# From the experts to the last stage: keys and values computed ahead of the gather, loads counted apart, additions spread

## The edit

It does the following.

- **PE:** the first two of the four key groups of the first sequence go ahead of `folded(E - 1)`, the other two behind it; then come both groups of the sequence's values, which no longer wait for exponentials. The last rows' transposes and product (`lasts`) move from ahead of `head(0)` to between `head(0)` and `cross(0)`, without a wait for `wC_in`.
- **DVE:** the buffers are cleared without the wait for `y_stored`. The bias of the values of the first sequence is added in `head(0)`. The bias of the last rows' product comes after `queries()`. The additions for tiles 1 to 7 are spread over the empty `t` places of tile 0.
- **ACT:** the copy of the last rows moves likewise; the wait for `wC_in` goes to the end of `cross(0)`.
- **SP:** the value and query weights and `bv` count on a semaphore of their own, `wV_in`. Both first contexts and `bv` are issued ahead of `wqkv1` and `ow`, and the last rows of the context before the wait for `y_stored`. The wait for `moe_added` with `fw1` and `fw2` goes behind `tile_c(0)`.
- `bv_sb` is placed where it is free earlier, and a gap of eight words is put in for that.

```
-            if after_head is not None:
-                after_head()
-            interleave(PLAN_C, c=cross(0, True), h=head(1))
+            beside = {} if after_head is None else after_head()
+            interleave(PLAN_C, c=cross(0, True), h=head(1), **beside)
...
-            load_c(wC_in, (WvT_sb, rows(WvT)), (WqT_sb, rows(WqT)), (WoT_sb, rows(WoT)))
+            load_c(wV_in, (WvT_sb, rows(WvT)), (WqT_sb, rows(WqT)))
+            load_c(wC_in, (WoT_sb, rows(WoT)))
             sp.wait_ge(y_ps, ST * (E - 1))
-            load_c(wC_in, (wqkv1_sb, rows(wqkv1T)), (ow_sb, rows(owT)))
...
             load_ctxc(0, 0)
+            load_c(wV_in, (bv_sb, bv.partition_broadcast(P)))
+            load_ctxc(1, 1)
+            load_c(wC_in, (wqkv1_sb, rows(wqkv1T)), (ow_sb, rows(owT)))
+            sp.wait_ge(y_ps, ST * E)
+            sp.dma_start(clast[0:B, :], ctx[:, S - 1:S, :].rearrange("b s d -> b (s d)")).then_inc(clast_in, 16)
             for s in range(2):
                 sp.wait_ge(y_stored[s], 16 * (E // 2))
-            sp.dma_start(clast[0:B, :], ctx[:, S - 1:S, :].rearrange("b s d -> b (s d)")).then_inc(clast_in, 16)
-            load_ctxc(1, 1)
-            load_c(wC_in, (bv_sb, bv.partition_broadcast(P)), (bo_sb, bo.partition_broadcast(P)),
+            load_c(wC_in, (bo_sb, bo.partition_broadcast(P)),
...
-            sp.wait_ge(moe_added, 2 * NT)
-            load_c(wF_in, (fw1_sb, rows(fw1T)), (fw2_sb, rows(fw2T)))
...
             tile_c(0, True)
+            sp.wait_ge(moe_added, 2 * NT)
+            load_c(wF_in, (fw1_sb, rows(fw1T)), (fw2_sb, rows(fw2T)))
...
             run(keys_out(0))
-            act.wait_ge(clT_ps, 1)
-            act.activation(clastT, ps[:, 5, 0:KD * B].rearrange("p (k b) -> p k b", k=KD), ACT.Copy).then_inc(clT_rdy, 1)
-            act.wait_ge(wC_in, 16 * WC)
-            phase_c(act, head, cross, tail, None, None)
+
+            def lasts_turned():
+                act.wait_ge(clT_ps, 1)
+                act.activation(clastT, ps[:, 5, 0:KD * B].rearrange("p (k b) -> p k b", k=KD), ACT.Copy
+                               ).then_inc(clT_rdy, 1)
+                return {}
+
+            phase_c(act, head, cross, tail, None, None, lasts_turned)
...
             dve.wait_ge(y_ps, ST * E)
-            for s in range(2):
-                dve.wait_ge(y_stored[s], 16 * (E // 2))
             step(dve.memset(PTd, 0.0))
...
                 layer_norm(0, tile_of(x_sb, i), xn, NT + i, xn_rdy[0])
                 yield
+                if isinstance(i, int) and i == 0:
+                    values_out(0, 0, 0)
+                    values_out(0, 0, 1)
                 yield
...
+            def values_out(i, b, n):
+                dve.wait_ge(v_ps, v_before(i, b) + (n + 1))
+                TT(v_c[:, n, :], ps[:, bV(n), :], bv_sb, ALU.add).then_inc(v_ev, 1)
...
             def other_tiles():
-                queries()
+                yield
                 dve.wait_ge(gathered, 32 * (NT - 1))
                 for i in range(1, NT):
-                    add_experts(i)
+                    for k in range(2):
+                        add_expert(i, k)
+                        if (i, k) not in ((1, 0), (NT - 1, 1)):
+                            yield
                 dve.wait_ge(wC_in, 16 * WC)
+                yield
+
+            def first_tile():
+                queries()
+                dve.wait_ge(vlast_ps, 1)
+                TT(vlast_all[0:B, :], ps[0:B, 7, :], bv_sb[0:B, :], ALU.add).then_inc(vlast_rdy, 1)
+                return {"t": other_tiles()}

             dve.wait_ge(wK_in, 16 * WK)
-            dve.wait_ge(vlast_ps, 1)
-            TT(vlast_all[0:B, :], ps[0:B, 6, :], bv_sb[0:B, :], ALU.add).then_inc(vlast_rdy, 1)
-            phase_c(dve, head, cross, tail, my, 43, other_tiles)
+            dve.wait_ge(wV_in, 16 * WV)
+            phase_c(dve, head, cross, tail, my, 43, first_tile)
...
-            folded(E - 1)
...
+                    opening = isinstance(i, int) and i == 0 and b == 0
+                    if opening:
                         pe.wait_ge(Qbd_rdy, 1)
                         pe.wait_ge(k_ev, KD)
+                        pe.wait_ge(v_ev, NV)
...
+                        if not opening:
+                            pe.wait_ge(exp_c, HG * bb + (n + 1))
+                            values(n, s)
...
+            def lasts():
+                pe.wait_ge(clast_in, 16)
+                for k in range(KD):
+                    ins = pe.transpose(ps[:, 5, k * B:(k + 1) * B], clast[0:B, chunk(k)], id_sb[0:B, 0:B])
+                ins.then_inc(clT_ps, 1)
+                pe.wait_ge(clT_rdy, 1)
+                group(ps[0:B, 7, :], [(clastT[:, k, :], WvT_sb[:, k, :]) for k in range(KD)], vlast_ps)
+                return {}
+
             pe.wait_ge(wK_in, 16 * WK)
-            run(keys(0, 0, None))
...
+            first_keys = keys(0, 0, None)
+            next(first_keys)
+            folded(E - 1)
+            run(first_keys)
+            pe.wait_ge(wV_in, 16 * WV)
+            for n in range(NV):
+                pe.wait_ge(k_ev, n + 1)
+                values(n, 0)
+            phase_c(pe, head, cross, tail, None, None, lasts)
```

More of the change, by code:

```diff
@@ L187, in perceiver_kernel @@
         W = Region(work_off, work_size)
-        h0, xe0, xe1, h1 = W.take(ST, HB, HB * T), W.take(D), W.take(D), W.take(ST, HB, HB * T)
+        h0, xe0, xe1, _, h1 = (W.take(ST, HB, HB * T), W.take(D), W.take(D), W.take(2 * KD),
+                               W.take(ST, HB, HB * T))
         hT, xe_sb = [h0, h1], [xe0, xe1]
@@ L208, in perceiver_kernel @@
         ctxT_c = W.take(KD, 2 * S)
+        bv_sb = W.take(D)
         PTd = W.take(H, P)
         Qbd1 = PTd.rearrange("p (b g) t -> p b g t", b=NB)
-        bv_sb, bo_sb, ob_sb, fb2_sb, fbias_sb = (W.take(D) for _ in range(5))
+        bo_sb, ob_sb, fb2_sb, fbias_sb = (W.take(D) for _ in range(4))
         decay_sb = W.take(H, T)
@@ L260, in perceiver_kernel @@
         b1_ps = sem("b1_ps")
-        gathered, gathered0, moe_added, wK_in, wF_in = (sem(n) for n in ("gathered", "gathered0", "moe_added", "wK_in", "wF_in"))
+        gathered, gathered0, moe_added, wK_in, wV_in, wF_in = (sem(n) for n in (
+            "gathered", "gathered0", "moe_added", "wK_in", "wV_in", "wF_in"))
         ctxc_in = [sem(f"ctxc_in{s}") for s in range(2)]
@@ L278, in perceiver_kernel @@
         N_CONST = 7
-        WA, WK, WC, WF = 6, 3, 16, 2
+        WA, WK, WV, WC, WF = 6, 3, 3, 13, 2
         q4 = [slice(32 * q, 32 * q + 32) for q in range(4)]
@@ L773, in cross @@
                         act.activation(oTc, ps[:, bPV, :], ACT.Copy).then_inc(oT_c, 1)
+                        first_at(act, i, 0, wC_in, 16 * WC)
                     yield
@@ L1065, in _, with add_expert @@
             step(dve.reduce_sum(same_b[0:NL, :], id_sb[0:NL, 0:NL].rearrange("p (q b) -> p b q", q=HQ), AX.X))
+            def add_expert(i, k):
+                ins = STT(x_sb[:, i, :], yg[:, 2 * i + k, :], wts[:, k, i:i + 1], x_sb[:, i, :],
+                          ALU.mult, ALU.add)
+                ins.then_inc(moe_added, 1)
+                dve.wait_ge(moe_added, 2 * i + k + 1)
             def add_experts(i):
                 for k in range(2):
[L1069 to L1072, removed]
+                    add_expert(i, k)
             dve.wait_ge(gathered0, 32)
@@ L1121, in cross @@
                     for n in range(NV):
-                        dve.wait_ge(v_ps, v_before(i, b) + (n + 1))
-                        TT(v_c[:, n, :], ps[:, bV(n), :], bv_sb, ALU.add).then_inc(v_ev, 1)
+                        if not (isinstance(i, int) and i == 0 and b == 0):
+                            values_out(i, b, n)
                         if n == 0 and b == NB - 1 and more:
@@ L1449, in keys, with values @@
                         yield
+            def values(n, s):
+                group(ps[:, bV(n), :],
+                      [(ctxT_c[:, k, s * S + n * P:s * S + (n + 1) * P], WvT_sb[:, k, :]) for k in range(KD)], v_ps)
             def cross(i, more):
@@ L1467, in cross @@
                                 pe.matmul(ps[q4[q], bPV, :], zero_c[0:1, 0:DH], bv_sb[0:1, :], start=True, stop=False)
-                        pe.wait_ge(exp_c, HG * bb + (n + 1))
-                        group(ps[:, bV(n), :],
-                              [(ctxT_c[:, k, s * S + n * P:s * S + (n + 1) * P], WvT_sb[:, k, :]) for k in range(KD)],
-                              v_ps)
+                        if not opening:
+                            pe.wait_ge(exp_c, HG * bb + (n + 1))
+                            values(n, s)
                         yield
@@ L1579, in tail @@
                 yield
-            pe.wait_ge(wK_in, 16 * WK)
-            run(keys(0, 0, None))
-            pe.wait_ge(clast_in, 16)
-            for k in range(KD):
-                ins = pe.transpose(ps[:, 5, k * B:(k + 1) * B], clast[0:B, chunk(k)], id_sb[0:B, 0:B])
-            ins.then_inc(clT_ps, 1)
-            pe.wait_ge(wC_in, 16 * WC)
```

(9 more changed lines are left out.)

2 lines of the change are left out of this document (1 added, 1 removed).

## The program it belongs to

```
y = ye[flat_e, min(pos, C - 1)] * valid          # the two rows of every token, gathered from the experts' results
x = x + (y.reshape(T, 2, D) * w).sum(1)          # added with the weights of the gate
x1 = layernorm(x)
q, k, v = x1 @ Wq.T + bq, ctx @ Wk.T + bk, ctx @ Wv.T + bv
x = x + softmax(q k^T / sqrt(32)) v @ Wo.T + bo   # 16 heads of 32
```

## Where the time went without the edit

| | |
|---|---|
| runs shown | 2120.76, 2123.53, 2127.91 us, median 2123.53 |
| the profiled execution | 2121.14 us, span on the core 2119.5 us, mean granted clock 0.967 |
| TensorE busy | 1954.7 us, 92% of the span |
| VectorE, ScalarE, GpSimd busy | 694.1, 543.6, 195.3 us (33, 26, 9%) |
| bytes moved | 374.96 MB, mean 177 GB/s |

### One profiled run, no edit

How to read it: one execution, slowest core, us unless ns; L and a number is a source line. 1 busy time by engine, 2 the same in 40 slices (tenths; PEclk the granted TensorE clock), 3 DMA queues, 4 the chain that set the end, 5 groups by cost and what they waited for, 6 DMA issues and landing times.

```text
span 2119.5 us, 37580 instructions
## 1 busy us (share of the span) xinstructions
PE 1954.7 (92%) x15760; PEld 1002.4 (47%) x15760; DVE 694.1 (33%) x1499; ACT 543.6 (26%) x1115; POOL 195.3 (9%) x182
## 2 busy tenths in 40 slices
PE   5888887999999999999995999999999999999956
PEld 2444464333333333333333657575666666565633
DVE  2566651221112111221123333434343333433322
ACT  1333211222222222222111223232323333332311
POOL 1222202000000000000002000000000000000000
PEclk9999999999999999999997999999999999999977
DMA  9544137999999999999975100000000000000000
GB/s 341 206 159 159 60 149 274 396 393 378 389 375 379 358 377 373 377 360 377 374 264 198 31 21 21 26 21 27 21 17 20 27 21 21 26 14 23 11 5 5
DMA packets 86296, 374.96 MB, mean 177 GB/s; under 512 B 7782, under 2 KB 25702, under 8 KB 53432
## 3 DMA queue, kind: packets, MB, share of 16 engines
q1 hardware_dynamic: 79544, 355.71, 44.0%
q0 software_dynamic: 6656, 17.77, 2.3%
HBM read 357.73 MB, written 16.45 MB: 177 GB/s over the span
## 4 chain that ended last, share of the span: by engine, by line
PE 70%; issue 19%; POOL 4%; DVE 3%; ACT 2%; DMA 1%; SPq 1%; POOLq 0%; DVEq 0%; ACTq 0%
PE ps L1200 26%; PE ps L1378 16%; PE ps L1360 16%; POOL arena L503 4%; PE ps L1368 2%; PE ps L1572 2%; PE ps L1386 1%; DMA arena<-in_wproj0T 1%; PE ps L1502 1%; PE ps L1210 1%; ACT arena L668 1%; PE ps L1260 1%; PE ps L1349 1%; PE ps L1460 1%; PE ps L1290 1%
## 5 line engine op out<-in xcount | busy, mean ns | idle before, releaser
L1200 PE MATMUL ps<-arena 128*128 128x512 f32 (+3 forms) x3208 | 914.4, 442 | 41.8 <-ACT arena L757 14.2
L1200 PEld LDWEIGHTS ps<-arena 128*128 128x128 f32 x3208 | 549.6, 195 | 371.7 <-issue 300.2
L1378 PE MATMUL ps<-arena 128*32 128x512 f32 x3072 | 373.6, 594 | 0.0
L1360 PE MATMUL ps<-arena 128*32 128x512 f32 x3072 | 362.7, 594 | 0.6 <-issue 0.6
L503 POOL TENSOR_TENSOR arena<-arena 128x1 f32<-128x1 f32 (+3 forms) x80 | 128.2, 1602 | 1135.8 <-DVE arena L837 646.5
L1021 DVE COPY arena<-ps 128x512 f32<-128x512 f32 x96 | 66.4, 691 | 485.6 <-PE ps L1378 485.6
L1360 PEld LDWEIGHTS ps<-arena 128*32 128x32 f32 x3072 | 107.3, 109 | 226.7 <-issue 226.6
L1378 PEld LDWEIGHTS ps<-arena 128*32 128x32 f32 x3072 | 99.2, 109 | 197.6 <-issue 191.5
L718 ACT ACTIVATE arena<-ps 128x512 f32<-128x512 f32 x96 | 57.3, 597 | 354.8 <-PE ps L1360 354.8
L1112 DVE TENSOR_REDUCE arena<-ps 128x1 f32<-128x257 f32 x128 | 54.2, 423 | 162.2 <-PE ps L1460 162.2
L747 ACT ACTIVATE arena<-ps,arena 128x257 f32<-128x257 f32 x128 | 60.6, 476 | 146.3 <-PE ps L1200 145.1
(11 more groups left out here) (190 smaller groups left out, 1327.8 us busy)
## 6 DMA issues: line engine op xcount, KB each, us to landing
arena<-in_w SPq DMA_DIRECT2D x64, 4096.0 KB, 13.7
arena<-in_ctxT SPq DMA_DIRECT2D x8, 2056.0 KB, 8.5
arena<-in_ctxT SPq DMA_DIRECT2D x32, 514.0 KB, 3.8
arena<-in_ctx SPq DMA_DIRECT2D x8, 2048.0 KB
xe_rows<-arena SPq DMA_DIRECT2D x8, 616.0 KB
arena<-in_b POOLq DMA_DIRECT2D x32, 154.0 KB, 7.6
arena<-xe_rows SPq DMA_DIRECT2D x32, 154.0 KB
y_rows<-arena POOLq DMA_DIRECT2D x32, 154.0 KB, 6.1
```

The source lines that it names most:

```text
L1200: ins = pe.matmul(dst, lhsT, rhs, start=(n == 0), stop=(n == len(pairs) - 1))
L1360: ins = pe.matmul(ps[q4[n], t, :], xeT[s][:, k, q4[t]], w1_sb[s][:, k, n * D:(n + 1) * D], start=(k == 0), stop=(k == KD - 1))
L1378: ins = pe.matmul(ps[q4[n], ST + t, :], hT[s][:, t, c, q4[n]], w2_sb[s][:, n * HB + c, :], start=(c == 0), stop=(c == HB - 1))
```

## On the chip

New time over old: 0.9946, so faster.

The changed kernel takes 2112.44 us (median of five runs, 2109.17 to 2115.96), where the kernel before took 2123.53. The ratio is 0.9946, with a 95% interval of 0.9928 to 0.9964, so it is faster, by 7.6 to 15.3 us. The prediction was 2113.0 in 2108.0 to 2119.0. The profiled execution took 2112.44 us, its span is 2110.9 us.

What follows compares the result with a forecast made beforehand. TensorE, busy 92% of the span, was taken to lose time only in a hole at 1120 to 1160 us; 2.0 + 0 + 3.4 - 10.1 - 6.4 + 1.75 = -9.3 from median 2122.3 gave 2113.0, range 2108 to 2119.

Steps and rivals of the forecast that it cites:

- 1, 2: product to root of tile 0: Fold, store and gathers move 2.8 us later; tile 0's layer-norm root, directly behind the last gather, comes 2.0 later.
- 4: queries to scores: Last rows' transposes, copy and product now stand between queries and scores, 4.6 us instead of 1.2: later by 3.4.
- 5: scores to softmax: VectorE's 14 additions for other tiles leave the path between first scores and softmax: earlier by 10.1 us.
- Step 3: From tile 0's layer-norm root to the end of queries: unchanged at 8.0 us, ends -1.5 and +2.3.
- Steps 6 and 7: Values off the path between softmax and transposes: 6.4 us earlier; transposes to second scores, after an idle TensorE: 1.75 later.
- Step 1: Two key groups ahead of the last expert's fold: fold, bias, store and gathers come 2.8 us later.
- upper end: Store between fold and gathers: taken at 0 extra with SyncE's queue just dry; at most 3.9 us later.
- Less than half left: Rival: store meets SyncE's queue tail (+3.9), last rows' product costs +3.0; only -2.4, about 2120 us; chance with parts 0.17.
- Keys that wait for the context: Rival: context lands only at 1110, fold comes 7.6 us later instead of 2.8; total -4.5, 2118 us; chance 0.05.
- Additions not hidden: Rival: VectorE's spread additions find no cover in tile 0's gaps, costing 9.4 us; about 2122 us; chance 0.05.
- The clock: Rival: TensorE stays at 1.2 GHz from queries to second scores, adding 12.9 us; +3.6, 2125.9 us or more; chance 0.05.
- full hold: Case: VectorE's buffer-clearing memset holds GpSimd up throughout; store 2.3 us later, result -7.0; chance 0.05.

Runs made afterwards that it cites:

- 16 extra products: Changed kernel plus 16 unread products on TensorE in its pause between the values and tile 0's transposes; 2106.54 us, ratio 0.9924.
- fold first: Changed kernel with the last expert's fold put back ahead of all four key groups; 2111.65 us, ratio 0.9949.
- 32 extra products: Changed kernel plus 32 unread products on TensorE in its pause between the values and tile 0's transposes; ratio 0.9983 to the kernel before.
- root and last rows: Changed kernel with tile 0's layer-norm root behind 8 gather issues and the last rows' product ahead of the queries; 2098.36 us, ratio 0.9889.
- queue dry: Changed kernel with the fold ahead of all keys and the two 4 MB weight loads behind SyncE's wait for the last store; 2109.77 us, ratio 0.9936.
- last rows first: Changed kernel with the last rows' transposes, copy and product ahead of tile 0's queries; 2112.05 us, ratio 0.9943.
- root behind 8 gathers: Changed kernel with tile 0's layer-norm root behind 8 of GpSimd's 16 gather issues instead of all; 2101.4 us, ratio 0.9893.

## Looking back

### Why the prediction was right, point by point

| step | expected | measured |
|---|---|---|
| 1, 2: product to root of tile 0 | +2.0 | 27.15 to 29.14: +2.0 |
| 3: root to end of queries | 0 (-1.5 to +2.3) | 8.01 to 8.98: +1.0 |
| 4: queries to scores | +3.4 | 1.23 to 4.28: +3.05 |
| 5: scores to softmax | -10.1 | 10.83 to 0.72: -10.1 |
| 6: softmax to transposes | -6.4 | 10.73 to 4.28: -6.45 |
| 7: transposes to second scores | +1.75 | 8.80 to 10.24: +1.44 |
| sum | -9.3 | -9.1 |

**The path.** Every step came within 1.0 us of its forecast. The fold started 3.60 after the product (3.63 expected), the context was there, the store landed in 2.4. The root came directly behind the last gather. That this, and not the wait for a load, is what the first half of the change runs into is shown from both sides: taking the load's wait away alone gave 0.14, and taking the root out from behind half of the gathers gave 9.

**Step 3** was off by 1.0, within its ends. I took the queries as before, 5.38; after a pause of 15 us they took 5.93, and the transposes 1.12 in place of 0.66. The run with 16 extra products shows that this is the clock.

**Steps 6 and 7** came out right in the sum, but they do not stand alone. The 10.7 of the kernel before held values at low clock, 9.59, which they would not have needed once the additions were out of the way: put back, they take 7.15 and cost 2.7 in all, with the pause of step 7 gone. Read as the price of that edit, the 6.4 was over twice too large.

**Step 1** likewise. I wrote 2.8 for the keys ahead of the fold and nothing for the store, because it would come 2.8 later. Both are right and they are the same 2.8: with the fold first the store takes 5.0, and 0.4 is all that is left. For a store beside a full queue the upper end was 3.9 more; 2.6 more was seen. The Trainium skill's rule that DMA engines take turns between queues (DMA: Bandwidth & Descriptors, Queues, rings and completion order) was weighed there. As the prediction read that rule, the store would hardly have been late; the measured 5.0 against 2.2 decides for the row. What holds the store up inside the transfer no run shows.

**The rivals.** Less than half left: no; the store found the queue dry, and ScalarE's stall of 1.66 did not come back (0.37 of idle between the small transposes and the product). Keys that wait for the context: no. Additions not hidden: no. The clock did not stay down. The memset ran beside the store, at 1112.33, and the store took 2.4 where it had taken 2.2, so the 2.3 that a full hold would have cost did not come. The first gather took 1.03 again, though the clears had ended by then (1115.08, the gather started at 1115.54). So the 0.08 over the last gather, which the prediction put down to the memset, is not the memset's.

**Luck.** The median came within 0.6 us of 2113.0. But the medians differ by 11.1 us, the profiled executions by 8.7 (2121.14 and 2112.44) and the stretches by 9.1, so that closeness is in part chance; the stretch is what bears the sum out. The store's 2.4 was narrow as well: it was issued at 1112.24, and the DMA share was 1.01 in 1108 to 1112. In the trace with 32 extra products, whose kernel is the same up to there, it took 3.5 and the first gather started 1.0 later. And step 7's +1.44 is one of a spread: behind the same pause the second keys alone took 0.5 to 2.1 over their 7.11 in other traces (last section).

**What the change is worth, part by part.** With the additions put together again, the time is that of the kernel before, so in this kernel spreading them carries all of the gain. By the stretch the rest even costs 3.1 (69.89 against 66.75): from the transposes to the second scores it takes 11.54 there, where it was 8.80, the last rows stand between queries and scores, and the root comes 1.9 later. The values' new place saves 2.7 when the additions are spread. The root stands behind 20 us of gather issues, so the earlier keys and values did not bring it forward. No run spreads the additions alone in the kernel before, so what they give without the rest is not shown.

### What to carry to other kernels

The longest wait in a chain is worth only the distance to the next one that ends as late; look up what the waiter's other inputs were doing, above all instructions that stand in the same in-order queue behind a row of DMA issues. A statistic that the path needs goes ahead of the issues that nothing needs yet. And two costs that depend on each other (an early store and a full queue, a moved product and the pause it leaves) are priced together, or only as a sum.

### What I had not expected of the hardware

The same pause of 3.27 us behind the first scores cost very different amounts. The second keys, 7.11 at full clock, took 7.61, 7.65 and 7.66 in three traces (fold first, changed, root and last rows), 8.02 with 32 extra products, and 8.94 to 9.25 in four others (16 extra products, queue dry, last rows first, root behind 8 gathers), with the same 3.27 us idle in front in all. With the additions together, behind 14.28 us, they took 8.94 too. The queries show the same: 5.93 behind a pause of 15.18 us, 5.77 behind 4.79, 5.47 behind 1.02 (root and last rows, clock 0.57 in 1128 to 1132), but 3.84 behind 1.14 with 16 extra products, at clock 1.00. So the length of the pause just ahead does not decide. These kernels differ in the order upstream, but there is one trace of each, and whether the order or the single execution moved the keys by up to 1.6 us is not shown. What decides it is left open.

In these traces a store of 154 KB from GpSimd took 5.0 to 7.3 us to land while SyncE's queue was full, and 2.2 to 2.5 when it had run dry, though the profile lists the two on different queues. In one trace it went out just before SyncE's queue was empty, and took 3.5.
